# First loads on two queues, first splits shared by two engines, and the last chunks finished on VectorE

**Trace summary.** One profiled execution on the slowest core, in us unless ns is written; L12 is line 12 of the kernel. 1 busy time (PEld: TensorE's weight loads), 2 busy tenths in 40 slices (PEclk: granted clock), 3 DMA queues, 4 the chain that ended last, 5 costly groups with the idle time before them and its releaser, 6 DMA issues.

```text
span 344.9 us, 4718 instructions; the slowest of 8 cores (342.6 to 344.9 us)
## 1 busy us (share of the span) xinstructions
PE 333.3 (97%) x1453; PEld 273.3 (79%) x1453; DVE 218.4 (63%) x217; ACT 161.6 (47%) x242; POOL 150.4 (44%) x66
## 2 busy tenths in 40 slices
PE   3999999999999999999999999999999999999993
PEld 1778888888888888888888888888888888888883
DVE  1998565554555555576557658557576676777783
ACT  0055644455444444536455444555444555444453
POOL 0725543525344353435525444454435535454420
PEclk9699999999999999999999999999999999999998
DMA  6999999999999999999999888886988888887536
GB/s 134 334 304 304 315 311 323 342 343 315 303 338 333 309 331 337 327 323 344 340 334 370 309 308 296 295 312 248 315 280 288 286 308 291 280 284 267 204 140 244
DMA packets 29113, 103.20 MB, mean 299 GB/s; under 512 B 3232, under 2 KB 3872, under 8 KB 29088
## 3 DMA queue, kind: packets, MB, share of 16 engines
q1 hardware_dynamic: 29088, 102.90, 90.7%
HBM read 39.97 MB, written 62.91 MB: 298 GB/s over the span
## 4 chain that ended last, share of the span: by engine, by line
PE 93%; DMA 2%; DVE 2%; issue 1%; ACT 1%; ACTq 0%; SPq 0%; DVEq 0%
PE xw L248 93%; DMA w_raw<-weight 2%; DVE product L216 1%; ACT result L294 1%; DVE x_hi L189 1%; ACTq L94 0%; SPq L159 0%; DVE w_hi L181 0%; DVEq L215 0%; ACTq L292 0%; DVE x_lo L195 0%; DVEq L211 0%; ACTq L290 0%; DVEq L194 0%; DVEq L178 0%
## 5 line engine op out<-in xcount | busy, mean ns | idle before, releaser
L294 ACT ACTIVATE result<-product,bias_sb 128x512 f32<-128x512 f32 (+1 forms) x241 | 160.3, 714 | 160.3 <-DVE product L216 130.2
L232 POOL TENSOR_TENSOR w_lo<-w_raw,w_hi 128x1024 fp32r<-128x1024 f32 (+2 forms) x62 | 150.2, 2423 | 180.1 <-DVE w_hi L181 180.1
L216 DVE TENSOR_TENSOR product<-xw,x_raw 128x1024 f32<-128x1024 f32 (+1 forms) x122 | 147.0, 1206 | 111.9 <-ACT result L294 81.1
L248 PE MATMUL xw<-x_hi,w_hi 128*128 128x512 f32 (+1 forms) x482 | 187.8, 390 | 4.1 <-DVE w_hi L181 4.1
L248 PE MATMUL xw<-x_hi,w_lo 128*128 128x512 f32 (+1 forms) x482 | 188.1, 391 | 0.0
L248 PE MATMUL xw<-x_lo,w_hi 128*128 128x512 f32 (+1 forms) x482 | 187.8, 390 | 0.0
L248 PEld LDWEIGHTS xw<-x_hi,w_hi 128*128 128x128 f32 x482 | 91.0, 189 | 23.7 <-issue 5.0
L248 PEld LDWEIGHTS xw<-x_hi,w_lo 128*128 128x128 f32 x482 | 91.0, 189 | 19.8 <-issue 1.1
L248 PEld LDWEIGHTS xw<-x_lo,w_hi 128*128 128x128 f32 x482 | 91.2, 189 | 19.1
L181 DVE CAST w_hi<-w_raw 128x1024 fp32r<-128x1024 f32 (+2 forms) x62 | 42.0, 679 | 1.5 <-DMA w_raw<-weight 1.5
L195 DVE TENSOR_TENSOR x_lo<-x_raw,x_hi 128x1024 fp32r<-128x1024 f32 (+1 forms) x16 | 20.5, 1280 | 1.4 <-DVE x_hi L189 0.5
## 6 DMA issues: line engine op xcount, KB each, us to landing
out<-result SPq DMA_DIRECT2D x119, 512.0 KB, 9.0
w_raw<-weight SPq DMA_DIRECT2D x59, 512.0 KB, 10.2
x_raw<-x SPq DMA_DIRECT2D x15, 512.0 KB, 12.7
x_raw<-x SPq DMA_DIRECT2D x2, 256.0 KB, 6.5
w_raw<-weight SPq DMA_DIRECT2D x2, 128.0 KB, 7.2
w_raw<-weight SPq DMA_DIRECT2D x1, 256.0 KB, 7.4
out<-result SPq DMA_DIRECT2D x1, 256.0 KB, 3.7
out<-result SPq DMA_DIRECT2D x2, 128.0 KB, 2.6
```

The lines of the kernel that those rows point to most:

```text
L216: nc.vector.tensor_tensor(product[:, u % PRODUCT_SLOTS, halves, rows], xw[:, u % PSUM_SLOTS, halves, rows], x_raw[:, j, halves, rows], ALU ...
L232: nc.gpsimd.tensor_tensor(w_lo[:, split, k], w_raw[:, raw, k], w_hi[:, split, k].bitcast(F32), ALU.subtract).then_inc(w_split, 1)
L248: done = nc.tensor.matmul(xw[:, u % PSUM_SLOTS, half, rows], w[:, n % WEIGHT_SLOTS, k, f], xs[:, row, k, rows], start=start and t == 0, st ...
L294: added = nc.scalar.activation(result[:, u % RESULT_SLOTS, half, rows], product[:, u % PRODUCT_SLOTS, half, rows], ACT_IDENTITY, bias=bias ...
```

**Starting point.**

| what | value |
|---|---|
| time, three runs | 346.05, 347.13 and 369.83 us, median 347.13 us |
| span of the profiled execution (core 6, the slowest) | 344.9 us |
| spans of the 8 cores | 342.6 to 344.9 us |
| mean granted TensorE clock of the cores | 0.988 (core 6) to 1.000 |
| PE busy | 333.3 us (97%) |
| DVE, ACT, POOL busy | 218.4, 161.6, 150.4 us |
| DMA, mean over the span | 299 GB/s |

**Task.**

```python
# r_emb_inputs (4096, 16, 256), weight (120, 256, 256), bias (120, 256), all float32
row_idx, col_idx = np.triu_indices(NUM_FIELDS, k=1)
p = emb_inputs[:, row_idx]
q = emb_inputs[:, col_idx]
out = jnp.einsum('bpe,pef->bpf', p, weight) * q + bias
```

**Change tried.** The inputs are laid out on the host so that each first piece is contiguous in memory. The pieces of field 0 go through SyncE's queue, those of weight 0 and weight 1 through ScalarE's queue at the same time. ScalarE makes the first `x_hi`, VectorE the first `w_lo` and `x_lo`. TensorE's opening matmuls are 12 of 256 columns on a constant instead of 7 of 512 on a written tile. ScalarE runs one activation on a constant ahead of its work. For the last two chunks VectorE both multiplies and adds the bias; the first of them is stored ahead of output half 0, and the second is stored through ScalarE's queue.

```diff
-UNITS = [(n, ALL, ALL_ROWS) for n in range(N - 1)] + [(N - 1, slice(h, h + 1), ALL_ROWS) for h in range(HALVES - 1)]
-UNITS += [(N - 1, slice(HALVES - 1, HALVES), slice(r, r + ROWS // 2)) for r in range(0, ROWS, ROWS // 2)]
-WARM_UP = 7
+UNITS = [(n, ALL, ALL_ROWS) for n in range(LAST)] + [(LAST, slice(0, 1), ALL_ROWS)]
+CHUNKS = [(LAST, slice(1, 2), slice(r, r + ROWS // 2)) for r in range(0, ROWS, ROWS // 2)]
+WARM_UP = 12
+WARM_COLUMNS = 256
...
         def _(sp):
             for k in range(HALVES):
-                sp.dma_start(x_raw[:, 0, k], x[0, :, k]).then_inc(first_field_loaded[k], 16)
-                load_weights(k)
+                sp.dma_start(x_raw[:, 0, k], x_first[k]).then_inc(first_field_loaded[k], 16)
             load(due for due in LOADS if due[0] <= 1)
             sp.dma_start(bias_sb[:], bias).then_inc(bias_loaded, 16)
...
+            sp.wait_ge(chunk_biased, 1)
+            store(len(UNITS))
+            sp.wait_ge(biased, len(UNITS))
+            store(len(UNITS) - 1)
...
         def _(dve):
-            nc.vector.memset(zeros[:], 0.0).then_inc(zeros_made, 1)
             for k in range(HALVES):
-                make_x_hi(k)
                 make_w_hi(k)
-                make_x_lo(k)
+                make_first_w_lo(k)
+                make_first_x_lo(k)
...
+            for c, (n, halves, rows) in enumerate(CHUNKS):
+                u = len(UNITS) + c
...
+                dve.wait_ge(summed, u + 1)
+                nc.vector.tensor_tensor(chunk_product[:, c], xw[:, u % PSUM_SLOTS, half, rows],
+                                        x_raw[:, j, half, rows], ALU.mult).then_inc(chunk_multiplied, 1)
+                dve.wait_ge(chunk_multiplied, c + 1)
...
+                nc.vector.tensor_scalar(result[:, CHUNK_SLOTS[c], half, rows], chunk_product[:, c],
+                                        bias_sb[:, n, half:half + 1], None, ALU.add).then_inc(chunk_biased, 1)
...
         def _(pool):
-            for k in range(HALVES):
-                make_w_lo(k)
...
         def _(pe):
-            pe.wait_ge(zeros_made, 1)
             for _ in range(WARM_UP):
-                nc.tensor.matmul(xw[:, PSUM_SLOTS - 1, 0], zeros[:, 0:P], zeros[:], start=True, stop=True)
+                nc.tensor.matmul(xw[:, PSUM_SLOTS - 1, 0, 0:WARM_COLUMNS], ones[:, 0:P], ones,
+                                 start=True, stop=True)
...
         def _(act):
+            for k in range(HALVES):
+                act.dma_start(w_raw[:, 0, k], w_first[k]).then_inc(w_loaded[k], 16)
+            act.dma_start(w_raw[:, 1], w_second).then_inc(w_loaded[HALVES], 16)
+            nc.scalar.activation(table[:], nc.const_aps.tensor(0.0, [P, 1], F32), ACT_IDENTITY)
+            for k in range(HALVES):
+                act.wait_ge(first_field_loaded[k], 16)
+                nc.scalar.activation(x_hi[:, 0, k], x_raw[:, 0, k], ACT_IDENTITY).then_inc(first_x_hi_made, 1)
...
+            n, halves, rows = CHUNKS[-1]
+            act.wait_ge(chunk_biased, len(CHUNKS))
+            act.dma_start(out[OUT_INDEX[n], :, halves, rows], result[:, CHUNK_SLOTS[-1], halves, rows]
+                          ).then_inc(stored[CHUNK_SLOTS[-1]], 16)
```

More of the change, by code:

```diff
@@ L23 @@
 F32R = mybir.dt.float32r
+BF16 = mybir.dt.bfloat16
 ACT_IDENTITY = mybir.ActivationFunctionType.Identity
@@ L31 @@
 ALL = slice(0, HALVES)
+ALL_ROWS = slice(0, ROWS)
 PAIRS = [(i, j) for i in range(FIELDS) for j in range(i + 1, FIELDS)]
@@ L55 @@
 W_PIECES += [(n, n + DUO, ALL) for n in range(DUO, N, DUO)]
-X_PIECES = [(0, slice(k, k + 1)) for k in range(HALVES)] + [(row, ALL) for row in range(1, FIELDS - 1)]
 W_PIECES_DONE = [max(m for m, (a, b, _) in enumerate(W_PIECES) if a <= n < b) + 1 for n in range(N)]
-X_PIECES_DONE = [max(m for m, (row, _) in enumerate(X_PIECES) if row == r) + 1 for r in range(FIELDS - 1)]
-W_LOADS = [(first - 1, False, m) for m, (first, _, _) in enumerate(W_PIECES) if first > 0]
+W_LOADS = [(first - 1, False, m) for m, (first, _, _) in enumerate(W_PIECES) if first >= DUO]
 X_LOADS = [(min(FIRST_USE[j] + 1, FIRST_AS_ROW[j] - 1 if j < FIELDS - 1 else N), True, j) for j in range(1, FIELDS)]
@@ L68 @@
 SPLIT_LEAD = 4
-ALL_ROWS = slice(0, ROWS)
-UNITS = [(n, ALL, ALL_ROWS) for n in range(N - 1)] + [(N - 1, slice(h, h + 1), ALL_ROWS) for h in range(HALVES - 1)]
-UNITS += [(N - 1, slice(HALVES - 1, HALVES), slice(r, r + ROWS // 2)) for r in range(0, ROWS, ROWS // 2)]
-WARM_UP = 7
+LAST = N - 1
+UNITS = [(n, ALL, ALL_ROWS) for n in range(LAST)] + [(LAST, slice(0, 1), ALL_ROWS)]
+CHUNKS = [(LAST, slice(1, 2), slice(r, r + ROWS // 2)) for r in range(0, ROWS, ROWS // 2)]
+ALL_UNITS = UNITS + CHUNKS
+CHUNK_SLOTS = [u % RESULT_SLOTS for u in range(len(UNITS), len(ALL_UNITS))]
+WARM_UP = 12
+WARM_COLUMNS = 256
 def w_splits(n):
@@ L85, in x_splits, with w_at, stores_into, bilinear_interactions @@
 def x_splits(n):
-    return [m for m, (row, _) in enumerate(X_PIECES)
-            if (0 < FIRST_AS_ROW[row] < SPLIT_LEAD if n is None else FIRST_AS_ROW[row] - SPLIT_LEAD == n)]
-def bilinear_interactions(nc, x, weight, bias, out):
+    return [row for row in range(1, FIELDS - 1)
+            if (FIRST_AS_ROW[row] < SPLIT_LEAD if n is None else FIRST_AS_ROW[row] - SPLIT_LEAD == n)]
+def w_at(piece, slots):
+    first, end, k = piece
+    return slice(first % slots, first % slots + end - first), k
+def stores_into(slot, units):
+    return sum(u % RESULT_SLOTS == slot for u in range(units))
+def bilinear_interactions(nc, x_first, x, w_first, w_second, weight, bias, out):
     with ExitStack() as ctx:
@@ L108, in bilinear_interactions @@
         result = sb("result", [P, RESULT_SLOTS, HALVES, ROWS], F32)
+        chunk_product = sb("chunk_product", [P, len(CHUNKS), ROWS // 2], F32)
         bias_sb = sb("bias_sb", [P, N, HALVES], F32)
-        zeros = sb("zeros", [P, ROWS], mybir.dt.bfloat16)
+        table = sb("table", [P, 1], F32)
         xw = ctx.enter_context(nc.psum_tensor("xw", [P, PSUM_SLOTS, HALVES, ROWS], F32))
@@ L118, in bilinear_interactions @@
         bias_loaded = sem("bias_loaded")
-        zeros_made = sem("zeros_made")
+        first_x_hi_made = sem("first_x_hi_made")
+        first_x_split = sem("first_x_split")
+        first_w_split = sem("first_w_split")
         w_hi_made = sem("w_hi_made")
@@ L126, in bilinear_interactions, with pieces_split @@
         biased = sem("biased")
+        chunk_multiplied = sem("chunk_multiplied")
+        chunk_biased = sem("chunk_biased")
         stored = [sem(f"stored{s}") for s in range(RESULT_SLOTS)]
-        def w_at(piece, slots):
-            first, end, k = piece
-            return slice(first % slots, first % slots + end - first), k
+        ones = nc.const_aps.tensor(1.0, [P, WARM_COLUMNS], BF16)
         block = ctx.enter_context(nc.Block())
+        def pieces_split(n):
+            return W_PIECES_DONE[n] - HALVES
         @block.sync
@@ L140, in load_weights @@
                 if first >= RAW_SLOTS:
-                    sp.wait_ge(w_split, W_PIECES_DONE[end - 1 - RAW_SLOTS])
+                    sp.wait_ge(w_split, pieces_split(end - 1 - RAW_SLOTS))
+                if first == RAW_SLOTS:
+                    sp.wait_ge(first_w_split, HALVES)
                 slots, _ = w_at(W_PIECES[m], RAW_SLOTS)
-                sp.dma_start(w_raw[:, slots, k], weight[first // DUO, :, first % DUO:first % DUO + end - first, k]
-                             ).then_inc(w_loaded[m % W_SEMS], 16)
+                sp.dma_start(w_raw[:, slots, k], weight[first // DUO - 1]).then_inc(w_loaded[m % W_SEMS], 16)
             def load_field(field):
-                sp.dma_start(x_raw[:, field], x[field]).then_inc(x_loaded[field - 1], 16)
+                sp.dma_start(x_raw[:, field], x[field - 1]).then_inc(x_loaded[field - 1], 16)
             def load(loads):
@@ L155, in load, with store @@
                         load_weights(index)
+            def store(u):
+                n, halves, rows = ALL_UNITS[u]
+                slot = u % RESULT_SLOTS
+                sp.dma_start(out[OUT_INDEX[n], :, halves, rows], result[:, slot, halves, rows]
+                             ).then_inc(stored[slot], 16)
             for k in range(HALVES):
-                sp.dma_start(x_raw[:, 0, k], x[0, :, k]).then_inc(first_field_loaded[k], 16)
-                load_weights(k)
+                sp.dma_start(x_raw[:, 0, k], x_first[k]).then_inc(first_field_loaded[k], 16)
             load(due for due in LOADS if due[0] <= 1)
@@ L163, in _ @@
             load(due for due in LOADS if 1 < due[0] < LOAD_LEAD)
-            for u, (n, halves, rows) in enumerate(UNITS):
+            for u, (n, _, _) in enumerate(UNITS[:-1]):
                 load(due for due in LOADS if due[0] == n + LOAD_LEAD)
                 sp.wait_ge(biased, u + 1)
[L168 to L172, removed]
+                store(u)
+            sp.wait_ge(chunk_biased, 1)
+            store(len(UNITS))
+            sp.wait_ge(biased, len(UNITS))
+            store(len(UNITS) - 1)
```

(94 more changed lines are left out.)

**Effect.** The edit hardly moved the run time (+0.28%).

The changed kernel takes 347.63 us (median of 22 runs) against 346.82 us before (22 runs); the 15 and 20 runs that the ratio rests on have medians of 347.54 and 346.77 us. The ratio is 1.0028, with a 95% interval of 1.0014 to 1.0041: about 1 us slower. In some executions the cores of one die run at a lower granted clock, and the ratios, single times and medians over cores in this text leave those out; in the profiled execution after the change these are cores 0 and 1.

A forecast was written before the change was run, and what follows sets the result against it. TensorE was taken as the limit between the first and last pairs, so only the ends could move: 1.3 us at the start plus 0.9 us at the end, 2.2 us off some 346.6, gives 344.4 us (range 343.0 to 346.6).

The forecast's parts named there:

- 1.3 us off at the start: Start: first weight about 1.0 us sooner on its own queue, plus perhaps 0.3 us from GpSimd freed of two subtractions.
- 0.9 us at the end: End: output half 0's store, now last on SyncE's queue, landed at 343.0 to 344.2 us, against about 344.4 before.
- What bounds the start: Start: TensorE held by pair 2, resuming at 18.01 us just after field 1's split, not by the first matmul.
- one rung: Start: one link in the chain first weight (8.69 us), GpSimd's two subtractions (to 16.67), field 1's split, pair 2 (18.01).
- GpSimd held it up: Start: field 1's split, 3.23 us long, was taken to be held up by GpSimd, finishing about 1.1 us after its subtractions.
- So an earlier first weight moves the whole ladder: Start: a first weight about 1.0 us sooner brings GpSimd's subtractions, field 1's split and pair 2 forward with it.
- the one that added up issue and quickest landing: End: last chunk's store issued near 340.4 us on ScalarE's queue, landed by 343.0; the quickest store needs 2.5 us.
- The rival named: Start: shared bandwidth delays weights 2, 3 and field 1; pair 2 some 2 us later, 348.6 us; no separate chance given.

**Why the prediction was wrong.**

The prediction gave 344.4 us (343.0 to 346.6): 1.3 us off at the start and 0.9 us at the end. Measured was 1.0028 of the kernel before, about 1 us slower. The main cause is the new start: alone it measures 1.0027 (1.0011 to 1.0044), the new end alone 1.0011 (0.9984 to 1.0037). Inside the start, weight 1 lands 1.6 us later than before, TensorE idles 3.4 us and runs at half clock behind that, and pair 8 begins 1.2 us later (0.45 and 1.0 us in two other profiles with this start). Pair 8 is the point from which TensorE runs nearly without a pause; times below are medians over the cores of a profile, unless a core is named.

- **What bounds the start was read rightly up to one rung.** Pair 2 waits for the split of field 1, and that split ends about 1.1 us after GpSimd's two subtractions (16.27 and 17.35 us on core 6 after). With weight 1's load moved to SyncE's queue, core 0 had GpSimd finished at 13.56 us before VectorE began that split's subtraction at 14.21 us, and it took 1.23 us instead of 3.2: GpSimd held it up, as assumed. The Trainium skill says in "SBUF — State Buffer", under "Who interferes with whom", that a VectorE instruction with two SBUF inputs contends with a GpSimd instruction that reads SBUF, and that the lock on the shared ports is exclusive; the trace agrees, with 3.2 against 1.23 us.
- **"So an earlier first weight moves the whole ladder" is the step that failed.** The first weight came 3.0 us sooner, not 1.0, and moved nothing behind pair 0. The ladder hangs on weight 1, the first piece that GpSimd subtracts after the change. Before, weight 1 landed at 9.46 us and VectorE, still busy with the first weight and field 0, came to it at 10.29 us, so an earlier first weight alone could bring the ladder forward by no more than 0.8 us. On ScalarE's queue weight 1 was issued at 1.98 us and landed at 11.03 us, 1.6 us later than before, while SyncE's queue moved weights 2 and 3 (landed at 10.06 us) and field 1. TensorE waited 2.0 to 4.5 us for it, and field 1 was split 0.46 us later than before. With weight 1 alone moved to SyncE's queue, behind field 0, it landed at 8.43 us and pair 2 began at 15.88 instead of 18.21 us, which is 1.25 us ahead of the kernel before: about what the prediction had counted on. The Trainium skill says in "DMA: Bandwidth & Descriptors", under "Issuing engines are not separate DMA queues", that DMAs of different engines run on the same 16 DMA engines and interleave, and that a second issuing engine saves only the time to initiate them. The trace agrees: the issue came 0.9 us sooner (2.92 us before), the landing 1.6 us later.
- **The price of TensorE's idle time was left out.** Before, TensorE came to pair 1 slowly and late, and what half clock there was (2 of 8 cores) lay ahead of pair 2, hidden by its wait. After, TensorE idled 3.4 us behind pair 0 and the granted clock stood at 0.50 on 7 of 8 cores behind that. Filled with matmuls on a constant, the gap brought no half clock, and pair 2 followed the split by 0.26 us instead of 0.88. Three kernels in which weight 1 came sooner (with 6 result slots, with 8, and with half stores: 24 cores) show the same price behind another wait, the one ahead of pair 2: pair 8 began at 32.1 to 32.7 us on the 8 cores that kept full clock there and at 33.3 to 34.4 us on the 16 that did not. The Trainium skill, in "TensorE: Matmul & The Clock Gate", under "What's actually happening", calls 1.2 GHz the state of an idle array; the windows of core 6 agree, with 0.50 right behind the idle stretch.
- **The sum at the start**, on the cores of the profile: field 1 split 0.46 us later, 0.62 us more between that and pair 2, 0.10 us more to pair 8, together 1.18 us where 1.3 us was to be gained.
- **The 0.9 us at the end did not come.** The last chunk was not ready sooner: VectorE's two steps for each chunk, with a wait between them, end 1.90 us after the last matmul starts, ScalarE's addition ended 1.79 us after it. The prediction had put it near 1.3 us (340.3 against 339.04 us). Its store was issued 0.9 us sooner on core 6, but that is the core on which it had been latest, and 0.4 us sooner in the median. With the new end alone it took 3.2 us to land (340.97 to 344.19 us on core 2) instead of the quickest 2.5 that the sum used, as the last four stores (1.05 MB) already move at 364 to 370 GB/s. The step that failed is the one that added up issue and quickest landing, as if the stores did not share the rate. The stretch behind the last matmul was 5.54 us with the new end alone and 5.57 us before.
- **The rival named** (the second queue shares the bandwidth, weights 2 and 3 and field 1 land later, pair 2 starts 2 us late, 348.6 us) had the right mechanism and named the wrong loads: it was weight 1 that came late, while weights 2 and 3 landed 0.65 us sooner (10.06 against 10.71 us) and field 1 0.8 us sooner (11.65 against 12.48 us). Pair 2 began 1.1 us late.
- **A gain at the start would hardly have reached the end, and how the loss reaches it is only partly shown.** With weight 1 moved, pair 8 began 1.1 us sooner than in the changed kernel, and TensorE stalled at 125 to 161 us, where the DMA engines carry 319 to 326 GB/s without pause. With half of each store left out for 60 pairs the stretch from pair 8 on took 304.59 us on every core instead of 306.88. With 8 result slots the changed kernel measured 1.0057 of the kernel before and the same with weight 1 moved 1.0059, though pair 8 began at 34.60 and 33.57 us: curing the late weight 1 cured the first 34 us and not the time. That the DMA limit takes part of the change's own microsecond is likely (with the new start alone, 0.45 us was lost by pair 8 and the stretch behind it took 306.00 us, against 304.59 in the first profile of the kernel before) but was not isolated: the kernel before stalled there too in one of its two profiles. How the loss is shared between the first 34 us and the middle, and why the new start should bring more stalls in the middle, stays open.

**What to carry to other kernels.**

Before a first load is brought forward, find the load that the next wait hangs on. If that one stays or slips, the time saved turns into idle time of TensorE, and half clock behind it adds to the loss (0.6 us here). A second queue puts its loads beside the first queue's, not ahead of them: weight 1 landed at 11.03 us from a second queue and at 8.43 us when it stood ahead of the large loads on one queue. And where the DMA engines are taken for over 100 us on end, a start that is 1 us sooner may not show in the time: here it needed bytes taken away, and deeper buffers did not help. With 8 result slots in place of 6 the changed kernel measured 1.0057, and 1.0028 with 6 (each against the kernel before on its own chip).

**What the runs showed of the hardware that was not expected.**

Contiguous first pieces landed far sooner than the same pieces cut out of larger rows: the first half of weight 0 at 4.53 us with one queue and contiguous pieces, at 7.70 us before, with the same order of issue on the same queue. The windows of 4 to 6 us on core 6 show it, before with 29 GB/s:

```profile
4.00:6.00 2.00, 1.01 (x3) 0.10 (x1) 0.00 (x0) 0.00 (x0) 0.00 (x0) 1.00 0.47 29
```

and after (there with two queues):

```profile
4.00:6.00 2.00, 1.15 (x3) 0.99 (x4) 1.32 (x3) 0.59 (x1) 0.00 (x0) 1.00 1.16 193
```

Why the DMA engines, busy for 0.47 of these 2 us, moved so few bytes of the old pieces was not tested. In the kernels with weight 1 sooner the granted clock fell to 0.50 on 16 of 24 cores, behind a wait of TensorE of 2.1 to 2.8 us ahead of pair 2, and stayed at 1.00 on the other 8, behind a wait of 1.6 to 2.4 us.
